# Decoder layers on one core: set-up run as two threads beside the first attention part, cross-attention keys and values formed one turn earlier

## The edit

The loads are put into six groups with a semaphore each, in the order of need; only the pieces that the first steps use are in the first group, and batch 0's rows of x go straight to their work buffer. In the start turn three threads run: R is parts 1 to 3 of batch 0 without the context map, A is the context map and after it the memory's norm, keys and values, B the rounding of part 1's weights. Fewer waits stand between VectorE's steps in the set-up. The forming of part 5's keys and values leaves part56 and becomes a thread part of its own, kv, run at the end of R one turn earlier: for batch 0 at the end of the first turn, for b in the middle turn after part13, for batch 3 at the end of the last turn. All strings of ORDER are new.

```diff
-                alone("start", part13(0))
-                turn("first", 0, part13(1))
+                turn("start", dict(zip("RAB", start)))
+                eng.wait_ge(loaded_late, 16 * len(late_loads))
+                with_memory("first", 0, in_turn(part13(1), kv(0, s1)))
                 with eng.Fori(1, B - 1) as b:
-                    turn("middle", b, both_parts(part56(b - 1), part13(b + 1)))
-                turn("last", B - 1, part56(B - 2))
-                alone("end", part56(B - 1))
+                    with_memory("middle", b, in_turn(part56(b - 1), part13(b + 1), kv(b, s1)))
+                with_memory("last", B - 1, in_turn(part56(B - 2), kv(B - 1, s5)))
+                turn("end", {"R": part56(B - 1)})
...
+            ctx_loads = [(IDB[:], a["identb"]), (CTXT[:, 0:1], a["ctxt"][:, 0:1]), (XWQ[:], a["xwq"]), (VEC[:, few_of], a["vec"][:, few_of]),
+                         (CST[:, ident_of], a["const"][:, ident_of]), (CST[:, rest_of], a["const"][:, rest_of])]
+            x_loads = [(RA.xb[:], a["x"][:, 0:QT]), (MASK[:], a["mask"])]
+            wf_loads = [(WF, a["wf"])]
+            mem_loads = [(MEM[:], a["mem"]), (VEC[:, many_of], a["vec"][:, many_of]), (MWKV, a["mwkv"])]
+            gate_loads = [(FG[:], a["fg"]), (FA[:], a["fa"]), (FB[:], a["fb"])]
+            late_loads = [(X[:], a["x"]), (MWQ[:], a["mwq"]), (CTXT[:, 1:B], a["ctxt"][:, 1:B]), (YWKV[:], a["ywkv"]),
+                          (YWD[:], a["ywd"]), (MWO[:], a["mwo"]), (YWQ[:], a["ywq"]), (YWO[:], a["ywo"]),
+                          (CST[:, turns_of], a["const"][:, turns_of])]
...
+                phase_a(dve, "dve", (part13(0, True), in_turn(maps(c0, START_BANKS), prepare()), quantise_weights()),
+                        part13, part56, part4, kv)
...
+                def kv(b, last):          # TensorE
+                    sem = sk
                     yield "kv0"
+                    pe.wait_ge(last["done"], 1)
                     pe.wait_ge(sem["ctx_in"], 1)
                     mm(PS[:, 0, :], cT[:, 0:P], YWKV[:], start=True, stop=True).then_inc(sem["kv_ps"], 1)
                     mm(PS[:, 1, :], cT[:, P:S], YWKV[:], start=True, stop=True)
                     mm(PS[:, 3, :], cT[:, P:S], YWD[:], start=True, stop=True).then_inc(sem["kv_ps"], 1)
+
+                def part56(b):
+                    sem = s5
                     yield "ln5"
```

More of the change, by code:

```diff
@@ L64 @@
     "start pe": (
-        "WWRWWRWWWWWWWWRRWWWRWWWWWWRRWWWRRWRRRWWRRRRRRWWRRRRRRWWRRWWWWRRWWRRWWWWRWWRRWWWRWWWWWWWWWWWWWWWRWWWR"
-        "WWWWWWWWWWWWWWRWWWRRWWWRWWWR"
+        "AWWWWWBRWWWWWWRAWWWRRWWWRRWRRRWWRRRRRRWWRRRRRRWWRRAWRRWWRRWWWWRWWRAWWAAARWWWRWAAAWWWWRWWWRAAWWWWWWWW"
+        "RWWWRRWWWRWWWR"
+    ),
+    "start pool": (
+        "RAABRR"
+    ),
+    "start dve": (
+        "BRBRBRRBRRAARRRAAARRRAAAARRRRRRRRRRRRRRRRRRRR"
+    ),
+    "start act": (
+        "RARRRRRARRRRRRRRRARRRRAAARAAAARBAARRRA"
@@ L205, in build @@
         go = {k: sem("go_" + k) for k in ("pe", "act", "dve", "pool")}
-        loaded = sem("loaded")
+        padded5 = sem("padded5")
+        rounded = sem("rounded")
+        quantised = sem("quantised")
+        mem_root = sem("mem_root")
+        mem_normed = sem("mem_normed")
+        ctx_loaded = sem("ctx_loaded")
+        x_loaded = sem("x_loaded")
+        wf_loaded = sem("wf_loaded")
+        mem_loaded = sem("mem_loaded")
+        gate_loaded = sem("gate_loaded")
         loaded_late = sem("loaded_late")
@@ L340, in flat, with in_turn @@
                 return ap.rearrange("p a d -> p (a d)")
[L342 to L350, removed]
-                    turn_end(eng, who)
-                def alone(kind, rest):
-                    merge(ORDER.get(kind + " " + who), {"R": rest}, filler)
-                    turn_end(eng, who)
-                alone("start", part13(0))
-                turn("first", 0, part13(1))
+            def in_turn(*parts):
+                for part in parts:
+                    yield from part
@@ new lines, in phase_a, with turn, with_memory @@
+            def phase_a(eng, who, start, part13, part56, part4, kv, filler=None):
+                def turn(kind, threads):
+                    merge(ORDER.get(kind + " " + who), threads, filler)
+                    turn_end(eng, who)
+                def with_memory(kind, b, rest):
+                    turn(kind, {"R": rest, "A": part4(b, 0), "B": part4(b, 1)})
+                turn("start", dict(zip("RAB", start)))
+                eng.wait_ge(loaded_late, 16 * len(late_loads))
+                with_memory("first", 0, in_turn(part13(1), kv(0, s1)))
@@ L368, in _ @@
-                for dst, src in late_loads:
-                    sp.dma_start(dst[:], src).then_inc(loaded_late, 16)
+                for loads, landed in ((ctx_loads, ctx_loaded), (x_loads, x_loaded), (wf_loads, wf_loaded), (mem_loads, mem_loaded),
+                                      (gate_loads, gate_loaded), (late_loads, loaded_late)):
+                    for dst, src in loads:
+                        sp.dma_start(dst, src).then_inc(landed, 16)
                 with sp.Fori(0, B + 2):
-                    turn_master(sp, list(s1.values()) + list(s4.values()) + list(s5.values()) + [v for h in sh for v in h.values()])
+                    turn_master(sp, list(s1.values()) + list(s4.values()) + list(s5.values()) + list(sk.values()) + [v for h in sh for v in h.values()])
@@ L382, in _, with prepare @@
                 nc.gpsimd.memset(vx1[:, :, :, HD:HD + 1], 1.0).then_inc(set_up, 1)
[L383 to L387, removed]
+                def prepare():
+                    yield "pads"
+                    for pad in (kp5, vx5, vxd):
+                        nc.gpsimd.memset(pad[:], 0.0).then_inc(padded5, 1)
+                    pool.wait_ge(padded5, 3)
+                    nc.gpsimd.memset(kp5[:, 0, :, HD:HD + 1], float(HD) ** 0.5).then_inc(padded5, 1)
+                    nc.gpsimd.memset(vx5[:, 0, :, HD:HD + 1], 1.0).then_inc(padded5, 1)
+                    yield "root"
+                    pool.wait_ge(mem_norm, 1)
+                    nc.gpsimd.tensor_tensor(RM.rs[:, 0:QT], RM.ve[:, 0:QT], NEG_HALF[:, 0:QT], ALU.pow).then_inc(mem_root, 1)
@@ L389, in roots, with nothing @@
+                def nothing():
+                    yield "nothing"
                 def roots(sem, R):
@@ L397, in roots, with norms13, part13 @@
                             .then_inc(sem["stat_out"], 1)
-                def part13(b):
+                def norms13():
                     ask = roots(s1, RA)
                     next(ask)
+                    for name in ("ln1", "ln2", "ln3"):
+                        yield name
+                        ask.send((0, QT))
+                def part13(b):
                     yield "cq"
@@ L406, in part13 @@
                     nc.gpsimd.tensor_copy(flat(RA.xb), flat(X[:, rows(b), :])).then_inc(s1["x_in"], 1)
-                    for name in ("ln1", "ln2", "ln3"):
+                    yield from norms13()
+                def kv(b, last):
+                    ask = roots(sk, RA)
+                    next(ask)
+                    yield "kv0"
+                    pool.wait_ge(last["done"], 1)
+                    nc.gpsimd.tensor_copy(cT[:], flat(CTXT[:, bass.ds(b, 1), :])).then_inc(sk["ctx_in"], 1)
+                    ask.send((0, H))
+                    for name, at in (("kv1", 0), ("kvd", H)):
                         yield name
-                        ask.send((0, QT))
+                        ask.send((at, H))
                 def part56(b):
@@ L474, in _, with quantise_weights @@
-                c0(V.tensor_scalar(wf, wf, 1.0, ROUND, ALU.min, ALU.add))
-                c0(V.tensor_scalar(WQ[:].rearrange("p w c d -> p (w c d)"), wf, ROUND, None, ALU.subtract))
+                def quantise_weights():
+                    c = Chain(dve, rounded)
+                    yield "sum"
+                    dve.wait_ge(wf_loaded, 16)
+                    V.tensor_reduce(qsum[:], WF[:].rearrange("p w c d -> p w (c d)"), AX.X, ALU.add,
+                                    apply_absolute_value=True).then_inc(quant_sum, 1)
+                    yield "scale"
+                    dve.wait_ge(quant_tot, 1)
+                    V.tensor_scalar(qscale[:], PS[:, 4, 0:4], 1.0 / (D * D), 1e-5, ALU.mult, ALU.max).then_inc(quantised, 1)
+                    dve.wait_ge(quantised, 1)
+                    c(V.reciprocal(qrec[:], qscale[:]))
+                    for w in range(4):
+                        wf = WF[:, w].rearrange("p c d -> p (c d)")
+                        ins = V.tensor_scalar(wf, wf, qrec[:, w:w + 1], -1.0, ALU.mult, ALU.max)
+                        n = c.put(ins)
+                    yield "round"
+                    c.need(n)
+                    wf = WF[:].rearrange("p w c d -> p (w c d)")
+                    c(V.tensor_scalar(wf, wf, 1.0, ROUND, ALU.min, ALU.add))
+                    yield "last"
```

(101 more changed lines are left out.)

276 lines of the change are left out of this document (121 added, 155 removed).

## What the kernel has to compute

```python
x = x + bitlinear_attention(layernorm(x), w_q, w_k, w_v, w_o)  # part 1: weights and tokens rounded, 16 heads, causal
x = x + cross_map(layernorm(x), ctx)                           # part 2: softmax((ctx Wq)(ctx Wk)^T) applied to x
x = x + lora_experts(layernorm(x), A, Bw, Wg)                  # part 3: top-1 of 8
x = x + memory_attention(layernorm(x), memory, ...)            # part 4: see below
x = x + cross_attention(layernorm(x), ctx, ...)                # part 5: keys and values from ctx, normalised per head
x = x + decoder_layer(x, ...)                                  # part 6 on: 32-head attention, 32 experts

def bitlinear(x, w):                       # part 1
    sw = 1.0 / clip(mean(abs(w)), 1e-5)
    wq = clip(round(w * sw), -1, 1) / sw   # per tensor
    sx = 127.0 / clip(max(abs(x), -1), 1e-5)
    return (clip(round(x * sx), -128, 127) / sx) @ wq.T

def memory_attention(hidden, memory):      # part 4
    Q = layernorm(hidden) @ Wq.T
    mn = layernorm(memory)                 # the same for all batches
    K, V = mn @ Wk.T, mn @ Wv.T
    xi = Q
    for _ in range(3):
        xi = entmax15(beta * xi @ K.T) @ V
    return xi @ Wo.T

def cross_attention(x, y):                 # part 5; the last 16 rows of y have weights of their own
    q = head_norm(x @ Wq + bq)
    k, v = head_norm(y @ Wk + bk), y @ Wv + bv
    return (attn(q, k, v) + attn(q, k_dca, v_dca)) @ Wo + bo
```

## Where the time went without the edit

| what | us |
|---|---|
| median of 3 runs | 2204.91 |
| the profiled execution, time and span | 2209.13 and 2207.3 |
| last of the ten loads landed, first work of VectorE | 18.39 |
| start turn: first matmul | 38.70 |
| first turn begins | 140.34 |
| middle turns begin | 388.73 and 679.82 |
| last turn begins | 973.23 |
| end turn begins | 1230.62 |
| first work of the next phase on GpSimd | 1337.63 |
| TensorE, VectorE, ScalarE, GpSimd busy | 1914.9, 1277.0, 982.5, 308.5 |

### One profiled run, no edit

One profiled execution on the slowest core, in us unless ns is written; L12 is line 12 of the kernel. 1 busy time (PEld: TensorE's weight loads), 2 busy tenths in 40 slices (PEclk: granted clock), 3 DMA queues, 4 the chain that ended last, 5 costly groups with the idle time before them and its releaser, 6 DMA issues. The chain is left out here.

```text
span 2207.3 us, 27514 instructions
## 1 busy us (share of the span) xinstructions
PE 1914.9 (87%) x9013; PEld 1201.8 (54%) x9013; DVE 1277.0 (58%) x3690; ACT 982.5 (45%) x2487; POOL 308.5 (14%) x235
## 2 busy tenths in 40 slices
PE   3888887887887888988978786999999988999997
PEld 2444554454555445454544444777777764555554
DVE  3246764777855777748667436877777742223223
ACT  2226766367761587625677022555554531101110
POOL 1001110312102211113111202221212200000000
PEclk9787999989878899699899978999999997999999
DMA  4000000000000000000000004000000001222222
GB/s 184 1 1 1 1 1 1 1 1 1 1 1 1 0 1 1 1 1 1 1 1 1 0 1 172 1 1 1 1 1 1 1 30 64 84 94 72 83 87 99
DMA packets 15162, 54.94 MB, mean 25 GB/s; under 512 B 2197, under 2 KB 2453, under 8 KB 13113
## 3 DMA queue, kind: packets, MB, share of 16 engines
q1 hardware_dynamic: 15032, 53.33, 6.7%
HBM read 52.13 MB, written 1.20 MB: 24 GB/s over the span
## 5 line engine op out<-in xcount | busy, mean ns | idle before, releaser
L1003 PE MATMUL PS<-IDB 128*128 128x512 bf16 x1545 | 409.6, 407 | 53.7 <-SPq L227 30.9
L934 ACT ACTIVATE mcl<-ms,nt 128x256 f32<-128x256 f32 x768 | 327.7, 498 | 79.6 <-DVE nt L689 36.4
L668 DVE BATCH_NORM_STATS2 bst<-mcl 128x6 f32<-128x512 f32 x384 | 258.8, 698 | 89.0 <-ACT mcl L934 80.0
L1003 PEld LDWEIGHTS PS<-IDB 128*128 128x128 bf16 x1545 | 156.8, 103 | 233.4 <-issue 85.1
L436 POOL TENSOR_TENSOR mroot<-mS,CST 128x8 f32<-128x8 f32 x72 | 117.8, 1637 | 585.6 <-DVEq L674 585.6
L1682 DVE TENSOR_TENSOR AC<-PS,WB 128x512 f32<-128x512 f32 x64 | 44.3, 692 | 249.7 <-PE PS L1767 249.7
L1445 ACT ACTIVATE fp<-fp,fn 128x128 f32<-128x128 f32 (+1 forms) x256 | 114.4, 447 | 138.4 <-DVE fn L1406 137.6
L1720 ACT ACTIVATE SG<-PS 128x512 f32<-128x512 f32 x66 | 39.4, 597 | 305.3 <-PE PS L1760 305.3
L1241 PE MATMUL PS<-wT,MV 128*128 128x256 f32 x384 | 114.9, 429 | 22.2 <-ACT wT L945 21.5
L1361 POOL TENSOR_TENSOR QR<-T 128x512 f32<-128x512 f32 x64 | 81.2, 1269 | 320.0 <-DVE T L1379 320.0
L1224 PE MATMUL PS<-MK,xi 128*128 128x256 f32 x384 | 105.3, 402 | 23.3 <-ACT ms L921 19.4
(11 more groups left out here) (296 smaller groups left out, 3205.6 us busy)
## 6 DMA issues: line engine op xcount, KB each, us to landing
WB<-scratch SPq DMA_DIRECT2D x35, 512.0 KB, 4.0
CW<-in_cw SPq DMA_DIRECT2D x35, 384.0 KB, 3.1
BWQ<-in_bwq SPq DMA_DIRECT2D x4, 1024.0 KB, 11.3
BWO<-in_bwo SPq DMA_DIRECT2D x4, 1024.0 KB, 13.2
VEC<-in_vec SPq DMA_DIRECT2D x1, 1477.0 KB, 7.1
ms<-in_wf SPq DMA_DIRECT2D x1, 1024.0 KB, 8.5
xi<-in_mwkv SPq DMA_DIRECT2D x1, 1024.0 KB, 11.1
X<-in_x SPq DMA_DIRECT2D x1, 1024.0 KB, 12.8
```

The costliest lines, as they stand in the source:

```text
L668: V.bn_stats(bst[:, h0 + j], pair.rearrange("p t n -> p n t")).then_inc(sem["sq"], 1)
L934: ins = A.activation(mcl[:, half, k % 2, t], ms[:, u], ACT.Relu, bias=nt[:, u:u + 1])
L1003: mm(PS[:, spare["bank"], :], IDB[:], IDB[:].unsqueeze(1).to_broadcast([P, 4, P]), start=True, stop=True, skip_group_check=True)
```

## On the chip

The edit saved 3.3% of the run time.

The changed kernel takes 2138.04 us (median of 4 runs, 2129.06 to 2141.49) against 2208.52 us of the kernel before, measured beside it (median of 4 runs, 2204.32 to 2213.62): a ratio of 0.9674, 95% interval 0.9634 to 0.9713, so about 70 us less. The profiled execution took 2137.51 us, its span is 2135.7 us.

What follows compares the result with a forecast made beforehand. The prediction took the attention phase's unoverlapped chain of vector steps at its two ends, and the thread mix between, as the bound: -23 -21 +5 -6 = -45, 2205 - 45 = 2160 us. It predicted 2158 us, 2136 to 2178 in 8 of 10 cases.

Steps and rivals of the forecast that it cites:

- The start: Start turn: quantised-weight projection at about 24 us, 28 earlier, after about 16 us of VectorE work; net 23 us less.
- the charge of 5 us for the memory's keys and values: Start turn: the memory's keys and values, 13 us on the path, move into gaps of the attention, charged at 5 us.
- The end: Last turn of the phase, one thread: without its keys and values the layernorm needs only the copy of x; 21 us less.
- The first turn: First turn takes on keys and values; memory threads set its end, added work only competes for VectorE; 5 us more.
- The middle and last turns: Middle and last turns: same work in another place; the rebalanced order may bring 3 us in each middle turn.
- The way to a slower kernel: First, middle and last turns: memory threads set fronts, 22 us chain exposed at ends; +88 against -44, 2249 us; slower 0.02.

## Afterwards

### Why the prediction was right on the ends and wrong on the turns between

**The total.** The forecast was 2158 us, 2136 to 2178; the measured 2138.04 lies 2 us inside the lower end. The two ends, forecast at 44 us less together, gave 47.3. The turns between, forecast at 1 us less in all (5 more in the first, 6 less in the middle turns), gave 22.8. That the time still fell inside the range is due to the range's width, and not to a mechanism that was foreseen for these turns.

**The main cause.** The 71.6 us between the two profiles have two parts, beside 1.6 us in later phases. Two thirds, 47.3 us, are the serial chains taken from the ends of the attention phase: 24.6 us in the start turn and 22.7 us in the end turn. The rest, 22.8 us net, comes from the turns between: the middle turns gave 14.3 and 10.6 us and the last 9.7, the first cost 11.8. In a middle turn the memory threads ask GpSimd for 18 square roots; the last parts the turn into a body and a tail. The whole gain lies in the tail (57.4 and 57.1 us before, 43.7 and 43.4 after), and not in the body (233.7 and 236.3 before, 233.1 and 239.4 after). These tails are the firmest number here: in all three profiles with the order of before and the keys and values in front or left out they took 57.1 to 57.7 us, in all four with the new order 43.4 to 44.7. Parts 1 to 3 are now done early in that tail: TensorE's products other than fillers take 37 us of it before and 25 after, and what is left of thread R, which runs everything but the memory attention, are the keys and values, and they fit beside the memory's last weights. Both halves of the change are needed: the new order shortens the tail, and the keys and values leave 14 us of VectorE in the body to the steps that the order brings forward. The two middle turns together took:

| | order of before | new order |
|---|---|---|
| keys and values in front | 584.5 us (the kernel before) | 610.3 us (order joined by hand, lower clock) |
| keys and values late | 627.1 us | 559.6 us (the changed kernel) |
| keys and values left out | 581.4 us | 560.8 us |

Moving the keys and values alone costs 42.6 us, the new order alone at most 25.8 us, both together save 24.9. The bottom row, one run each, says why: in the new order the moved work is free (559.6 with it, 560.8 without). The new strings also hold fewer fillers (matmuls of TensorE whose result nobody reads), 276 letters W in a middle turn instead of 305. In the first middle turn's tail that is 7.4 us of filler time before and 5.4 after, too little for the 13.7 us; in the body it is 73.5 and 61.6 us, and whether the steps brought forward needed that room was not tested by itself.

**The start, forecast 23 us less: right, 24.6, in part by luck.** The step held that VectorE has about 16 us of work before the first projection with rounded weights and can begin with it at 6 to 8 us, when the first small loads land, so that the projection would come at 24 us; it came at 26.47. No run shows a begin at 6 to 8 us, and no row was given for it: VectorE's first step, the sum over the weights to be rounded, waits for all of them and began when they had landed, at 10.51. From there the projection took 16.0 us, but not with the terms of the sum. The context map's steps on VectorE, counted in, come only after the projection, the first at 36.99. Two terms were not in the sum. ScalarE's table load of 1.28 us, which ran at 0.74 us beside the loads before, where the forecast had every engine idle, now stands at 24.46 in the chain, between the transposes of the rounded tokens and their copy. And the four steps that scale the weights took 3.58 us instead of 2.06. Against the later begin the charge of 5 us for the memory's keys and values, now in gaps of the attention, was too high: the projection came 25.4 us earlier and the turn's end 24.6, so at most about 1 us was lost in between. With the same start in other runs the start turn took 112.3 to 121.6 us, at granted clocks from 0.87 to 0.72 in it, so its gain is some 19 to 28 us. The forecast did not say how much comes from the loads: with every engine held until the first four groups had landed, the projection moved back by 8.1 us, so the threads and the other edits of the set-up give 17.3.

**The end, forecast 21 us less: right, 22.7, with half of the mechanism missing.** The forecast held that with the keys and values gone the layernorm needs only its copy and everything follows. That is so only because the fillers were cut as well. With the keys and values moved but the old order kept, the end turn took 96.4 us: the layernorm was done at 1279.0, and TensorE worked through 80 fillers until 1293.35 before it took up the transposes. With the new order, 14 fillers stand there and the turn took 84.3. So 10.6 us come from the move and 12.1 from the new order.

**The first turn, forecast 5 us more for VectorE's added work: 11.8, and another reason.** With the keys and values left out the new order still took 260.0 us there, against 260.2 with them and 248.4 before. The added work is free; the price is paid by the order that brings parts 1 to 3 forward to make room, and the last root of the memory threads comes 216.3 us into the turn instead of 204.2. Without that order the price is no smaller: with the keys and values behind everything else in the old order, the first turn took 263.1 us, its tail 59.0 instead of 44.2. The forecast gave part 3 some 24 us from its last root to its end. The start turn of before, without memory threads, takes that long (116.51 to 140.34); beside the memory threads part 3 stored its rows at 358.45, 59.6 us after that root at 298.84, and 30 us were left of the turn.

**The middle and last turns, forecast 3 us less in each middle turn and none in the last: 14.3, 10.6 and 9.7.** This is the step that failed. It called them the same work in another place, and left the order at a small gain. It did not ask what stood at the end of a middle turn: parts 1 to 3, whose products held TensorE between and behind the memory's own up to 671.5 us and whose rows were stored last (672.22 against 668.77). The trace of before had this: the tail of 57.4 us stood beside one of 44.2 in the first turn, where thread R has only parts 1 to 3. In the last turn the tail did not shrink (43.9 and 46.0); there the body did, from 213.5 to 201.7 us. In the order of before it was 215.8 with the keys and values left out, so their leaving the front is not enough; with them in front in the new order it was 224.6, so the order is not enough either. Which of its steps gains there was not taken apart.

**The way to a slower kernel** was forecast as fronts set by the memory threads with a chain of 22 us exposed at the end of the first, the two middle and the last turn, 88 us in all and 2249 us, at a chance of 0.02. With the move made in the order of before the chain did appear: the tails were 22.5 us longer in both middle turns, and 14.8 and 14.5 in the first and the last, 74 us. The mechanism was real; the new order is what avoided it. That this kernel took 2247.55 us, so near to 2249, is partly chance: its end turn gave 10.6 us where the forecast counted 21.

### What to carry to other kernels

Before moving a chain between stages, find what ends each stage, by the last request of the long thread and what is left behind it; a chain goes where an engine that it needs is free, and what stands there must have been moved forward first. In a fixed order the filler work placed for a wait outlives the wait: when the wait goes, the fillers set the time, so they have to be fitted again. A move judged with the old order (here 42.6 us worse in two turns) says nothing about the move with a fitted one.

### What the runs showed of the hardware

The same instructions in the same order did not always take the same time. The middle turns of before took 291.1 and 293.4 us at a granted clock of 0.88, and with only the start turn changed 297.8 and 300.2 at 0.86 and 0.85. The first middle turn of the changed kernel took 276.8 us at 0.88, and 268.9 at 0.93 in the run whose loads were held together and whose later turns are the same. Where TensorE was granted its lower level, 1.2 GHz, it had next to no idle time left: in the profile with the new start alone, the stretch from 449 to 469 us had a granted clock of 0.50, TensorE was busy 19.86 of 20 us, only 2.41 of them with fillers, and VectorE 9.25; in the 20 us before, at 0.83, they were busy 14.61 and 15.90. A matmul of the memory's weights with its values took 634 ns there and 379 between 529 and 569 us, at 1.00. Differences of a turn below some 8 us are therefore not read as causes here; what made the clock fall in one run and not in another was not tested.

At either level a filler's pace can be read from the end turn of the kernel with the keys and values late and the rest in the order of before: its first fillers start 0.43 us apart, at a granted clock of 0.52, and 72 of them then take 15.42 us, 0.214 us each, at 1.00. The Trainium skill, "TensorE: Matmul & The Clock Gate", section "Wait — 56ns, not 53.3ns?", gives 426.7 and 215.7 ns from start to start for 512 columns at the two levels; the trace agrees.

VectorE's steps that scale the weights were slowed while GpSimd's memsets ran beside them. Before, each of the four took 486 ns, with no memset near; in the changed kernel the median was 1034 ns, and with the loads held together the first took 2440 ns and the others about 470 (in this order below; columns: least, median, greatest duration in ns, first and last start).

```profile
L472 DVE TENSOR_SCALAR ms<-ms,qrec x4: 486/486/489, 27.8 to 29.4; 128x512 f32<-128x512 f32 x4
```

```profile
L514 DVE TENSOR_SCALAR ms<-ms,qrec x4: 489/1034/1265, 14.8 to 17.6; 128x512 f32<-128x512 f32 x4
```

```profile
L517 DVE TENSOR_SCALAR ms<-ms,qrec x4: 467/474/2440, 22.8 to 26.0; 128x512 f32<-128x512 f32 x4
```

In the changed kernel GpSimd's memsets stand from 15.09 to 18.5 us, over three of the four steps; the first step, begun at 14.80, took 489 ns. With the loads held together the first step began at 22.82, just after a memset at 22.68, and ended at 25.26, when the third memset was over (24.99). The sum over the weights, a reduction, took 2.29 us beside memsets before (both from 18.4 on) and 2.29 without them in the changed kernel. The Trainium skill, "SBUF — State Buffer", section "SBUF: two separate sides", says that a step of VectorE in a mode that uses two ports and a step of GpSimd need the same pair of ports, and that whoever starts first has it for a whole instruction while the other waits. The steps of the changed kernel fit that; the 2440 ns are a wait through three memsets and not through one. That the memsets are the cause was not tested by moving them.
